# Key staging of the second layer and a weight load issued by GpSimd instead of SyncE, in a two-layer gated cross-attention block

**Profile.** How to read it: one execution, slowest core, us unless ns; L and a number is a source line. 1 busy time by engine, 2 the same in 40 slices (tenths; PEclk the granted TensorE clock), 3 DMA queues, 4 the chain that set the end, 5 groups by cost and what they waited for, 6 DMA issues and landing times.

```text
span 650.6 us, 10817 instructions
## 1 busy us (share of the span) xinstructions
PE 583.8 (90%) x3552; PEld 450.4 (69%) x3552; DVE 471.9 (73%) x1152; ACT 436.7 (67%) x812; POOL 238.4 (37%) x498
## 2 busy tenths in 40 slices
PE   2644788999999999999999999999999999999886
PEld 1222566777878777777878787777778786767675
DVE  5351878686969788796869697887969696966444
ACT  3251755677776877676777868776777778678952
POOL 4440435261534334251615343342515152341120
PEclk9965999999999999999999999999999999999999
DMA  5842006000000000000000000000000000000000
GB/s 169 334 152 74 8 17 109 18 10 17 15 22 9 22 14 20 8 18 17 18 19 16 19 9 22 14 19 9 19 8 11 8 11 10 10 8 2 10 8 17
DMA packets 24694, 21.44 MB, mean 33 GB/s; under 512 B 9872, under 2 KB 23680, under 8 KB 23744
## 3 DMA queue, kind: packets, MB, share of 16 engines
q1 hardware_dynamic: 22272, 15.14, 8.1%
q0 software_dynamic: 1888, 4.87, 2.5%
q10 hardware_dynamic: 480, 0.75, 0.5%
HBM read 12.61 MB, written 5.24 MB: 27 GB/s over the span
## 4 chain that ended last, share of the span: by engine, by line
PE 64%; ACT 13%; POOL 8%; DVE 7%; issue 7%; ACTq 0%; DVEq 0%; POOLq 0%
PE bank L743 12%; PE bank L751 12%; PE bank L746 11%; PE bank L790 7%; PE bank L833 7%; PE bank L745 5%; PE bank L822 4%; ACT L659 3%; POOL rt L549 3%; ACT pt L659 2%; ACT L697 2%; PE bank L819 2%; PE bank L820 2%; PE bank L912 1%; POOL a_rs L461 1%
## 5 line engine op out<-in xcount | busy, mean ns | idle before, releaser
L659 ACT ACTIVATE pt<-bank 128x512 f32<-128x512 f32 x192 | 109.3, 602 | 9.0 <-PE bank L822 5.5
L1093 DVE TENSOR_REDUCE mx<-bank 128x4 f32<-128x512 f32 x128 | 86.1, 684 | 8.3 <-PE bank L790 7.5
L708 ACT ACTIVATE ht_hi<-bank 128x512 fp32r<-128x512 f32 (+1 forms) x96 | 50.5, 543 | 61.4 <-PE bank L751 60.7
L743 PE MATMUL bank<-w_r,at_hi 128*128 128x352 f32 x256 | 88.3, 346 | 3.5 <-DVE work L1201 0.9
L458 POOL TENSOR_SCALAR a_ve<-a_mv 128x1 f32<-128x1 f32 x32 | 9.1, 284 | 216.0 <-DVE a_mv L1063 215.1
L746 PE MATMUL bank<-w_r,at_lo 128*128 128x352 f32 x256 | 82.2, 323 | 0.0
L1138 DVE SCALAR_TENSOR_TENSOR work<-bank,cw,work 128x176 f32<-128x176 f32 x128 | 45.3, 396 | 42.4 <-ACT work L725 28.4
L1232 DVE TENSOR_TENSOR ht_lo<-bank,ht_hi 128x512 fp32r<-128x512 f32 (+1 forms) x96 | 58.0, 618 | 18.4 <-ACT ht_hi L708 18.3
L1093 DVE TENSOR_REDUCE q0b<-bank 128x4 f32<-128x512 f32 x64 | 42.6, 688 | 36.6 <-PE bank L790 36.4
L822 PE MATMUL bank<-qt,k 128*128 128x512 f32 x128 | 54.1, 443 | 7.4 <-DMA qt<-mt 3.3
L743 PEld LDWEIGHTS bank<-w_r,at_hi 128*128 128x128 f32 x256 | 48.4, 189 | 15.4 <-DVE work L1201 5.8
(11 more groups left out here) (163 smaller groups left out, 1540.0 us busy)
## 6 DMA issues: line engine op xcount, KB each, us to landing
w_r<-in_w POOLq DMA_DIRECT2D x1, 3168.0 KB, 11.1
x<-in_x SPq DMA_DIRECT2D x16, 128.0 KB, 2.1
work<-in_w_up SPq DMA_DIRECT2D x2, 1024.0 KB, 6.1
k<-kd SPq DMA_DIRECT2D x128, 12.0 KB
out<-y SPq DMA_DIRECT2D x16, 128.0 KB, 1.7
w_r<-in_w POOLq DMA_DIRECT2D x1, 1536.0 KB, 7.1
kd0a<-down_hi SPq DMA_DIRECT2D x2, 512.0 KB
pt<-in_w_down SPq DMA_DIRECT2D x1, 1024.0 KB, 22.4
```

The lines of the kernel that those rows point to most:

```text
L659: act.activation(pt[:, g, :], PV[g % 2][:, :], ACT.Exp, scale=float(HD[L]) ** -0.5)\
L708: act.activation(ht_hi[:, 4 * t:4 * t + cols // P, :], DOWN[b][:, 0:cols].rearrange("p (k t) -> p k t", t=P), ACT.Copy)\
L743: pe.matmul(o, a_hi, w_hi, start=first, stop=False, skip_group_check=free)
L1093: dve.tensor_reduce(o, QK[(1 + m) % 2][:, :].rearrange("p (g t) -> p g t", t=T), AX.X, ALU.max, negate=True).then_inc(S["a_r"], step)
```

**Starting point.**

| what | value |
|---|---|
| median of 3 runs | 653.55 us (652.01 to 655.19) |
| the profiled execution's span | 650.6 us |
| PE busy | 583.8 us (90%) |
| DVE busy | 471.9 us (73%) |
| ACT busy | 436.7 us (67%) |
| POOL busy | 238.4 us (37%) |
| share of PE in the chain that ended last | 64% |
| moved by DMA | 21.44 MB, mean 33 GB/s |

**Reference program.**

```python
# x: (16, 128, 256), ctx_512: (16, 128, 64)
x = x + tanh(g_xattn[0]) * L0_xattn(layernorm(x), ctx_512, ctx_512)   # 16 heads of 16 in 4 groups, then @ Wc.T + bc
x = x + tanh(g_ffn[0])   * L0_ffn(layernorm(x), w_gate, w_up, w_down)  # silu * up, 2 of 4 kept, inner width 1024
x = x + tanh(g_xattn[1]) * L1_xattn(layernorm(x), ctx_512, ctx_512)   # 32 heads of 8 in 8 groups
x = x + tanh(g_ffn[1])   * L1_ffn(layernorm(x))                       # 8 experts of width 176, best 2, and a shared one
```

**Change tried.** The three writes of `kd1` and the load of the down weights leave SyncE's `stage_keys` and become two one-time steps of GpSimd, `stage_keys_1` (placed at 20000) and `load_down` (at 30000). `load_w13`, which stood at 61, is placed at 40000. GpSimd no longer waits for its own late constants (ScalarE and TensorE wait for them where they are used, as before). ScalarE's `round_down`, which overwrites `kh`, now also waits for the first layer's staging itself. On TensorE the waits for `at_hi` and `at_lo`, until now a step of their own, stand at the start of the next step; the order of the matmuls stays.

```diff
--- before.py
+++ after.py
@@ -200,7 +200,9 @@
                 (3, 1): [58491],
                 "one_hot_1": [-11725],
                 "late_constants": [24996],
-                "load_w13": [61],
+                "load_w13": [40000],
+                "stage_keys_1": [20000],
+                "load_down": [30000],
                 "load_w2": [80360],
             },
             "Act": {
@@ -222,8 +224,8 @@
                 (0, 1): [-1272, -1125, 1621, 1727, 3080, 4372, 5878, 7533, 9827, 10033],
                 (1, 0): [12633, 16179, 17889, 19242, 20545, 22954, 25084, 28315, 30810, 30811],
                 (1, 1): [11343, 17832, 18192, 19630, 21061, 22142, 22909, 23562, 24493, 26674, 27223, 29747],
-                (2, 0): [40913, 43206, 43207, 44676, 46174, 50799, 51022, 52507, 52737, 53443],
-                (2, 1): [41823, 44672, 44836, 44837, 52109, 52264, 56478, 56479],
+                (2, 0): [40913, 43207, 44676, 46174, 50799, 51022, 52507, 52737, 53443],
+                (2, 1): [41823, 44836, 44837, 52109, 52264, 56478, 56479],
                 (3, 0): [62720, 62721, 67431, 67482, 69795, 69922, 70871],
                 (3, 1): [56809, 57045, 57046, 57752, 58221, 58222, 58601, 58894, 60897, 62455, 68659, 68660, 69301, 69659, 71223, 71285, 72899, 74382, 74526, 76358, 76405, 76406],
             },
@@ -340,9 +342,6 @@
                     sp.dma_start(kd0a[:, a], kh.bitcast(F32)).then_inc(S["scratch_k0"], 16)
                 sp.wait_ge(S["c_kl"], 2)
                 sp.dma_start(kd0b.rearrange("g d n -> (g d) n"), kl.bitcast(F32)).then_inc(S["scratch_k0"], 16)
-                sp.dma_start(down_raw, w_down.rearrange("(k p) n -> p k n", p=P)).then_inc(S["ld_down"], 16)
-                for a, part in enumerate((kh, kh, kl)):
-                    sp.dma_start(kd1[:, a], part.bitcast(F32)).then_inc(S["scratch_k1"], 16)
                 sp.wait_ge(S["scratch_k0"], 16 * 3)
 
             def first_keys_1():
@@ -450,7 +449,6 @@
                                    base=0, pattern=[[-1, E], [1, E]], channel_multiplier=0).then_inc(S["c_late"], 1)
                 pool.affine_select(out=tie[:, 1], in_=tie[:, 1], compare_op=ALU.is_ge, fill=1.0,
                                    base=0, pattern=[[1, E], [-1, E]], channel_multiplier=0).then_inc(S["c_late"], 1)
-                pool.wait_ge(S["c_late"], 12)
                 yield
 
             def rstd(pre, n, mv, ve, rs):
@@ -559,6 +557,18 @@
                     yield
                     drop(1, i, b)
 
+            def stage_keys_1():
+                pool.wait_ge(S["c_kh"], 2)
+                pool.wait_ge(S["c_kl"], 2)
+                for a, part in enumerate((kh, kh, kl)):
+                    pool.dma_start(kd1[:, a], part.bitcast(F32)).then_inc(S["scratch_k1"], 16)
+                yield
+
+            def load_down():
+                pool.wait_ge(S["c_kl"], 2)
+                pool.dma_start(down_raw, w_down.rearrange("(k p) n -> p k n", p=P)).then_inc(S["ld_down"], 16)
+                yield
+
             def load_w13():
                 pool.wait_ge(S["ld_up"], 16 * KT)
                 pool.dma_start(w13_r[:, :, 0:2 * I1], w13.rearrange("(k p) n -> p k n", p=P)).then_inc(S["ld_w13"], 16)
@@ -572,7 +582,7 @@
                 pool.dma_start(w2_r[0:I1 - full, NT1 - 1, :], w2[full:I1]).then_inc(S["ld_w2"], 16)
                 yield
 
-            merge("Pool", (attention_1, attention_2, ffn_1, ffn_2), (one_hot_1, late_constants, load_w13, load_w2))
+            merge("Pool", (attention_1, attention_2, ffn_1, ffn_2), (one_hot_1, late_constants, stage_keys_1, load_down, load_w13, load_w2))
 
 
         @block.scalar
@@ -608,6 +618,7 @@
                 yield
 
             def round_down():
+                act.wait_ge(S["scratch_k0"], 16 * 3)
                 act.wait_ge(S["scratch_k1"], 16 * 3)
                 for s in range(2):
                     act.wait_ge(ld_k0[s], 16 * 3 * G0)
@@ -880,12 +891,12 @@
                         wait(pe, "f_h0", n - 1)
                 wait(pe, "f_norm", n)
                 turn(UP[0], lambda k: f_xn[:, P * k:P * (k + 1)], KT).then_inc(S["f_xt_ps"], 1)
-                yield
-                wait(pe, "f_at_hi", n)
-                wait(pe, "f_at_lo", n)
                 if L == 0:
                     for c in range(2):
                         yield
+                        if c == 0:
+                            wait(pe, "f_at_hi", n)
+                            wait(pe, "f_at_lo", n)
                         for b_, off, name in ((0, 0, "f_g"), (1, I0, "f_u")):
                             if b_:
                                 yield
```

**Effect.** New time over old: 1.0159, so slower.

The changed kernel takes 663.99 us (median of 4 runs, 662.23 to 664.86) beside 654.37 us for the kernel before (median of 4). The ratio on record, which is worked out from the runs and is not the quotient of these two medians (1.0147), is 1.0159, with a 95% interval of 1.0125 to 1.0194. The change makes the kernel slower by about 10 us, where 641.5 us were forecast. The profiled execution's span is 662.2 us.

The account below looks back on a forecast made before the run. TensorE bounds the steady part but starves in the first 60 us. Keys 13 us sooner, less 1 us for four further GpSimd issues, give 653.5 - 12 = 641.5 us, range 634 to 649.

Parts of the forecast that it names:

- The start-up chain ahead of the gap: GpSimd, first 60 us: no early wait for the up weights (9.90 us idle), so unit 1's chain starts about 4.9 us sooner.
- Both waits go: GpSimd's 9.90 us idling for the up weights and SyncE's 17.25 us on two second-layer key copies both vanish.
- The staging takes 10 to 13 us alone and up to 23 us beside the copies: First layer's 1.5 MB, from about 20.5 us; keys arrive between 38 and 50, likeliest near 44, 13 us sooner.
- The rates of 116 to 153 GB/s: Speed at which the staging was said to move once the weights were in.
- an even sharing between the two queues: Staging beside the second layer's 1.5 MB on another queue: if they share the rate, up to 23 us.
- The expert weights' load "behind later steps" is free: GpSimd's load of the expert weights placed behind later steps: the chain starts about 4.9 us sooner.
- TensorE sets the pace afterwards: After unit 2's score product: the gain should reach the end, 653.5 - 12 = 641.5 us.
- The strongest way to slower: GpSimd held by copies and down weights from about 20.5 to 55; product near 64, 660 us; slower overall 0.05.

Follow-up runs that it names:

- run 5: Not a label: "run" is a verb in "let the start-up run 5 us earlier", said of the kernel before with load_w13 at 40000 instead of 61; ratio 1.0067.

**Why the prediction was wrong.**

The main cause: the product with unit 2's keys, which ends the start-up, began at 67.89 us instead of 57.42, and what lies behind it took about as long as before (594.3 against 593.2 us). It began late because the first layer's staging, on which its keys depend, landed at 54.9 us instead of 44.3. In the kernel before, SyncE's queue held the three key copies of the second layer behind the staging. In the changed kernel GpSimd issues them at 21 us, and they run beside it. With the copies alone put off to 38.4 us and everything else as changed, the staging landed at 41.2; with all three of GpSimd's transfers put off, at 38.8; with the loads of w13 (the expert weights) and of the down weights put off and the copies left at 21 us, still at 52.2.

From the staging's landing to the product it took 13.0 us in the changed kernel and 13.1 in the kernel before, so this part neither gained nor lost. It could have gained: with w13 alone put later it took 5.8 us. In the kernel before, the copies, landing until 55.3 us, lay across the key loads; in the changed kernel it is w13, issued at 38.6 us and landed at 66.1.

Point by point:

- *The start-up chain ahead of the gap comes about 4.9 us sooner, since GpSimd no longer waits for the up weights.* Right: the last transposes ahead of the gap began at 39.68 instead of 44.72 us.
- *Both waits go.* Wrong. SyncE is no longer held for 17.25 us by two of the copies, but it waits 26.4 us for the staging to land. The hold was not what decided: SyncE came out of its issues at 44.58 us, and the staging, for which it must wait anyhow, landed at 44.3. The hold had covered this wait and ended 0.3 us after it.
- *The staging takes 10 to 13 us alone and up to 23 us beside the copies, so the keys arrive between 38 and 50 us.* This is the step that failed, and it decided the outcome. Alone, with all of GpSimd's transfers behind the keys, it took 18 us (20.8 to 38.8); beside the copies, with the down load only from 37.5 us on and w13 behind the keys, 31 us (21.0 to 52.2); in the changed kernel 34 us (20.9 to 54.9). Two errors lie in it. The rates of 116 to 153 GB/s were not those of the staging: the 153 GB/s, from 45 to 55 us, are the copies and the key loads, as the staging had landed at 44.3. Once its last part moved by itself, it went at 98 to 104 GB/s with a DMA share of 0.25. And an even sharing between the two queues was assumed, where the packet records of the changed kernel show 6 packets of the staging against 47 of the copies from 25 to 28 us. The Trainium skill, "DMA: Bandwidth & Descriptors", section "Why a DMA increments its semaphore by 16 and not by 1", states that the slowest dimensions of the two sides decide over how many of the 16 engines a transfer is split. By that rule each write of kd0a (the high part of the staged keys), whose outermost dimension is 4, runs on four engines; the share of 0.25 agrees. The same page, section "Rules for kernel authors", says that spreading DMAs over several issuing engines brings no bandwidth, as all run on the same DMA engines and interleave. The staging's 18 us alone and 31 us beside the copies agree with the first of these; how the engines share is told by the packet counts above.
- *The expert weights' load "behind later steps" is free.* This was not priced at all, and it should have been: its new place put 3168 KB onto the DMA engines at 38.6 us, where they lay across the key loads and landed only at 66.1. Moved alone in the kernel before, it let the start-up run 5 us earlier and still made the kernel slower, 1.0067 (1.0033 to 1.0101), with the product at 61.52 us.
- *TensorE sets the pace afterwards, so a gain at the gap reaches the end.* It held for the loss: 594.3 against 593.2 us behind the product. It did not hold for the gain where there was one. With all three transfers behind unit 2's keys the product started at 44.63 us, about as early as forecast, and the kernel took 0.9958 of the time before (0.9934 to 0.9983), not 0.98: the down weights then landed only at 62.55 us, ScalarE waited 8.93 us for them ahead of their rounding, TensorE waited 8.34 us behind it, and 605.4 us were left behind the product. In every order that was tried, some step of the start-up waited for these bytes.
- *The strongest way to slower: GpSimd itself is held 17.25 us by its transfers, and the time is 660 us.* Not what happened; that the time came near (663.99 us) is chance. GpSimd's issues took 1.43, 0.56, 1.10 and 0.81 us. The transfers did not hold their issuer; they held back SyncE's staging.

What stays open: with the copies at 21 us and both loads put off, by the packet counts less than half of the staging's delay falls into the time in which most of the copies moved; why it stayed slow after 34 us was not followed. The rest behind the product is 3 to 4 us longer in three of the kernels, which is within the spread of one kernel's executions. The moved waits on TensorE, whose matmul order is unchanged, were not tried by themselves. Written in eight parts, the staging still landed only at 50.9 us: SyncE was held for 15.01 us while issuing the parts, and the last 4-byte packet took 7.1 us beside w13. That the sharing of few engines is the whole reason for the lopsided packet counts is therefore not shown.

**What to carry to other kernels.**

An issuer that is held may be waiting through something that it would have to wait for anyhow: look for what the next step needs, and when that landed, before pricing the hold as a gain. Before a transfer is moved to a second queue, ask what it will then run beside, and whether that is what the next wait ends on. Place a large load by when its bytes will be on the DMA engines, not by when its issue fits into an engine's program. A rate read while several transfers run is not the rate of the one that matters; read it where that one is alone.

**What the runs showed of the hardware.**

- Two queues on the DMA engines did not share evenly. In the changed kernel SyncE's queue started 6 packets of 8192 bytes (mean 1900 ns) from 25 to 28 us, while GpSimd's started 47 (mean 667 ns). In the kernel before, SyncE's writes issued from 22.37 us moved no packet until 29.3, while GpSimd's load of w13 moved from 20.9 to 29.9.
- SyncE was held while issuing large writes one behind the other: 17.25 us for two copies before, 6.15 us for one write after, 15.01 us for eight writes of 128 KB. GpSimd was busy for 0.55 to 1.43 us with each row of its issues, with up to 32.1 us to landing.
- With an outermost dimension of 4, the two 512 KB writes moved at 98 to 104 GB/s with a DMA share of 0.25 at their end. They held back four of the sixteen landing marks of a 1024 KB load beside them (40.6 us for the twelfth, 57.6 for the last). Written in eight parts, they let this load land in 10.7 us instead of 25.8.
- One packet of 4 bytes, the last of a write, took 7.1 us while the DMA engines moved 373 GB/s, most of it for w13 (45 to 50 us, with the writes in eight parts).
